# Attention's last masks on GpSimd, a root moved behind the exponentials, and the last two output tiles finished singly

### What does this kernel compute?

```python
def block(x):
    x = x + layernorm(attention(layernorm(x)))
    x = x + layernorm(experts(layernorm(x)))

def attention(x):
    q, k, v = split(x @ w_qkv + b_qkv)
    scores = q @ k.T / hd + slope * (pos_k - pos_q)
    scores = where(pos_k <= pos_q, scores, -inf)
    return softmax(scores) @ v @ w_proj + b_proj

def experts(x):
    scores = sigmoid(x @ gate_w.T)
    sel = top_k(scores + expert_bias, 2)
    routed = swiglu_of_expert(x[token] * score)     # grouped by expert
    shared = silu(x @ sw1.T) * (x @ sw3.T) @ sw2.T
    return shared.at[token].add(routed)
```

### What does the change do?

1. The last step's diagonal units are cut by GpSimd as in the other steps; the 32 mask matmuls go, with the mask's load. GpSimd's casts of the shared expert's weights and its multiplications of chunk 1's heads, which stood behind its cuts, are placed between them.
2. The root ahead of unit 20 is taken behind the last exponential, ahead of the last copy of attention's values.
3. In the list, the places of chunk 2 come before the root of chunk 3's second norm instead of behind a hidden unit, and one row of chunk 2 is scaled later; chunk 3's second transposed half is copied out by VectorE instead of ScalarE.
4. The last two tiles of the tail are summed, normalised and stored one by one.

```diff
...
 
 
 PROJ_AT = [2, 3, 4, 5]
-ROOTS_AT = [14, 20]
+ROOTS_AT = [14]
 
 
 def diagonal(v):
     _, qc, j = SCORE_UNITS[v]
     return j >= 4 * qc
-
-
-def cut_apart(it, v):
-    return it < STEPS - 1 and diagonal(v)
 
 
 def cuts(it, v):
...
 WEIGHTS_AT = {3: 2, 4: 1, 9: 2, 10: 1}
 WEIGHTS_FROM = 2 * 12
 HEADS_AT = {78: (0,), 79: (1,), 82: (2, 3)}
+SPLITS_AT = {(STEPS - 1) * BATCHES + 4: (0,), (STEPS - 1) * BATCHES + 5: (1,)}
+NEXT_AT = {(STEPS - 1) * BATCHES + 10: (0, 1)}
 PIECES_AT = table_batches()
 
 
...
         ("tr", 2, 1), ("hilo", 2), ("xs", 1, 0), ("proj", 3, 1), ("gate", 2), ("norm", 3, 0),
         ("root", 3, 0), ("norm", 3, 1), ("x1", 3),
         ("hid", 2, 0), ("logits", 2), ("high", 2, 0), ("pool low", 2, 0), ("xs", 1, 1), ("route", 2),
-        ("rows", 2, 0, 0, 3), ("norm", 3, 3), ("norm", 3, 4), ("root", 3, 1), ("norm", 3, 5),
-        ("hid", 2, 1), ("pos", 2), ("hid", 2, 2), ("high", 2, 1), ("rows", 2, 0, 3, 4), ("xs", 2, 0),
-        ("tr", 3, 0), ("tr", 3, 1), ("rows", 2, 1, 0, 2), ("hilo", 3), ("gate", 3), ("logits", 3),
+        ("rows", 2, 0, 0, 3), ("norm", 3, 3), ("norm", 3, 4), ("pos", 2), ("root", 3, 1),
+        ("norm", 3, 5), ("hid", 2, 1), ("hid", 2, 2), ("high", 2, 1), ("xs", 2, 0), ("tr", 3, 0),
+        ("tr", 3, 1), ("rows", 2, 0, 3, 4), ("rows", 2, 1, 0, 2), ("hilo", 3), ("gate", 3), ("logits", 3),
         ("high", 2, 2), ("rows", 2, 1, 2, 4), ("xs", 2, 1), ("route", 3), ("pos", 3), ("low", 2, 1),
         ("low", 2, 2), ("xs", 3, 0), ("xs", 3, 1), ("table",), ("hid", 3, 0), ("high", 3, 0),
         ("low", 3, 0), ("hid", 3, 1), ("high", 3, 1), ("low", 3, 1), ("hid", 3, 2),
...
 RING = 4
 LATE_ROWS = (16, 17, 18, 20, 21, 22, 23, 28, 29, 30, 31)
 ROWS_IN_FIRST = 7
+LAST_TR = ("tr", CHUNKS - 1, 1)
 G_PARTS = ((slice(0, P), slice(0, MT - 1)), (slice(0, MROWS[-1]), slice(MT - 1, MT)))
 
 
...
 
 TAIL = [("down", 0, 0), ("down", 0, 1), ("add", 0, 0), ("down", 1, 0), ("add", 0, 1), ("add", 1, 0),
         ("down", 1, 1), ("add", 1, 1), ("down", 2, 0), ("add", 2, 0), ("down", 2, 1), ("add", 2, 1),
-        ("down", 3, 0), ("add", 3, 0), ("down", 3, 1), ("add", 3, 1)]
+        ("down", 3, 0), ("add", 3, 0), ("down", 3, 1, 2), ("add", 3, 1, 2), ("down", 3, 1, 3),
+        ("add", 3, 1, 3)]
+FINALS = 2 * CHUNKS
+
 ON_POOL = 2 * CHUNKS - 1
 
 
...
                 if c + 2 < CHUNKS:
                     load_results(c + 2)
                 for h in range(2):
-                    store_y(c, h)
+                    if 2 * c + h < FINALS - 1:
+                        store_y(c, h)
                 if c + 2 < CHUNKS:
                     load_x1(c + 2)
+            for n, t in enumerate((2, 3)):
+                sp.wait_ge(f_out[0], FINALS + n)
+                sp.dma_start(out_chunks[CHUNKS - 1, :, t:t + 1, :], y_t[(CHUNKS - 1) % 2][:, t:t + 1, :]
+                             ).then_inc(y_stored[(CHUNKS - 1) % 2], 16)
             for n in range(2):
-                sp.wait_ge(y_stored[n], 16 * 2 * CHUNKS // 2)
+                sp.wait_ge(y_stored[n], 16 * (2 * CHUNKS // 2 + n))
 
 
         @block.gpsimd
         def _(pool):
-            pool.dma_start(future[:, :], future_in).then_inc(mask_in, 16)
             pool.dma_start(upper[:, :], upper_in).then_inc(upper_in_place, 16)
             pool.memset(ones_b[:, :], 1.0).then_inc(ones_set, 1)
             pool.memset(empty[:, :, :], 0.0).then_inc(ones_set, 1)
...
             def cut(g, n):
 
                 it, v = divmod(2 * g + n, NS)
-                if not cut_apart(it, v):
+                if not diagonal(v):
                     return
                 wait_alone(pool, b_exp, (it * NS + v) * 2 + 2)
                 block = probs[:, v % 4, :, 0:P]
...
                     normalise_group(c, g)
 
             no_weight = pool.to_reg(0.0)
-            for g in range((STEPS - 1) * BATCHES):
+            for g in range(STEPS * BATCHES):
                 it, b = divmod(g, BATCHES)
                 if g:
                     for n in range(2):
                         cut(g - 1, n)
                 for piece in PIECES_AT[g]:
                     alibi_piece(*piece)
-                if b == BIASES_AT and it + 1 >= 2:
+                if b == BIASES_AT and 2 <= it + 1 < STEPS:
                     biases(it + 1)
                 if g >= WEIGHTS_FROM:
                     for _ in range(WEIGHTS_AT.get(b, 0)):
...
                             routed_weights()
                 for group in HEADS_AT.get(g, ()):
                     normalise_group(0, group)
+                for k in SPLITS_AT.get(g, ()):
+                    pool.wait_ge(c_sraw[k], 16)
+                    pool.tensor_copy(s13_hi[:, k, :, :], s13_raw[k][:, :, :]).then_inc(c_shi, 1)
+                for group in NEXT_AT.get(g, ()):
+                    normalise_group(1, group)
             for n in range(2):
-                cut((STEPS - 1) * BATCHES - 1, n)
-            for k in range(2):
-                pool.wait_ge(c_sraw[k], 16)
-                pool.tensor_copy(s13_hi[:, k, :, :], s13_raw[k][:, :, :]).then_inc(c_shi, 1)
-            normalise_heads(1)
+                cut(STEPS * BATCHES - 1, n)
+            for group in range(2, GROUPS):
+                normalise_group(1, group)
             pool.wait_ge(b_pv, STEPS * NS)
             for u in PLAN:
                 if u[0] == "heads":
...
                 act.wait_ge(v_stored[s], 16 * CHUNKS)
             for it in range(STEPS):
                 act_step(it)
+            root(2)
             copy_out(STEPS - 1, 3)
 
 
...
 
             act.wait_ge(b_pv, STEPS * NS)
             for u in PLAN:
-                if u[0] == "tr":
+                if u[0] == "tr" and u != LAST_TR:
                     _, c, h = u
                     if c and h == 0:
                         act.wait_ge(c_use, used(("gate", c - 1)))
...
                 elif u[0] == "experts":
                     act_experts()
 
-            for n in range(2 * CHUNKS):
+            for n in range(FINALS - 1):
                 c, h = divmod(n, 2)
                 cols, t = slice(2 * h, 2 * h + 2), 2 * h + 1
                 act.wait_ge(f_chain, 3 * n + 2)
...
                     act.wait_ge(y_stored[c % 2], 16 * 2)
                 act.activation(y_t[c % 2][:, t, :], ps[:, tail_bank(c, t), :], ACT.Identity,
                                bias=nmr_c[:, t:t + 1], scale=rstd_c[:, t:t + 1]).then_inc(f_act, 1)
+
+            for n, t in enumerate((2, 3)):
+                c = CHUNKS - 1
+                act.wait_ge(f_chain, 3 * (FINALS - 1 + n) + 2)
+                act.activation(std_c[:, t:t + 1], var_c[:, t:t + 1], ACT.Sqrt).then_inc(f_std, 1)
+                if n == 0:
+                    act.wait_ge(f_nmr, FINALS)
+                    act.activation(y_t[c % 2][:, t, :], ps[:, tail_bank(c, t), :], ACT.Identity,
+                                   bias=nmr_c[:, t:t + 1], scale=rstd_c[:, t:t + 1]).then_inc(f_act, 1)
+
 
 
         @block.vector
...
                 dve.tensor_tensor(g_lo[0:r, m, :], g_c[0:r, m, :], g_hi[0:r, m, :],
                                   ALU.subtract).then_inc(c_glo, 1)
 
+            def last_transposed():
+                u = LAST_TR
+                dve.wait_ge(c_use, used(u))
+                for d in range(2, 4):
+                    last = dve.tensor_copy(xT[:, d, :], ps[:, bank(u) + d % 2, :])
+                last.then_inc(c_free[slot(u)], 1)
+
             def last_hilo():
                 c = CHUNKS - 1
                 dve.wait_ge(c_use, used(("hid", c - 1, MT - 1)))
...
                     dve.wait_ge(f_x1[c % 2], 32 * (c // 2 + 1))
                 wait_alone(dve, f_norm, n + 1)
                 last = dve.tensor_tensor(y[:, t, :], y[:, t, :], x1[:, t, :], ALU.add)
-                if n >= ON_POOL:
-                    dve.wait_ge(f_act, n + 1)
-                    last = dve.tensor_tensor(y[:, t + 1, :], y[:, t + 1, :], x1[:, t + 1, :], ALU.add)
                 last.then_inc(f_out[0], 1)
+
+            def tile_variance(n, t):
+                c = CHUNKS - 1
+                dve.wait_ge(f_sum, TT * c + t + 1)
+                dve.bn_stats(st_c[:, t, :], ps[:, tail_bank(c, t), :]).then_inc(f_chain, 1)
+                wait_alone(dve, f_chain, 3 * n + 1)
+                cc.link(dve, dve.bn_aggr(mv_c[:, t, :], st_c[:, t, :]))
+                dve.tensor_scalar(var_c[:, t:t + 1], mv_c[:, t, 1:2], EPS, None, ALU.add
+                                  ).then_inc(f_chain, 1)
+
+            def tile_inverse(n, t):
+                dve.wait_ge(f_std, n + 1)
+                dve.reciprocal(rstd_c[:, t:t + 1], std_c[:, t:t + 1]).then_inc(f_chain, 1)
+                dve.wait_ge(f_chain, 3 * n + 3)
+
+            def final_tiles():
+                c, n = CHUNKS - 1, FINALS - 1
+                y, x1 = y_t[c % 2], x1_t[c % 2]
+                tile_variance(n, 2)
+                tile_inverse(n, 2)
+                dve.scalar_tensor_tensor(out=nmr_c[:, 2:3], in0=mv_c[:, 2, 0:1], scalar=-1.0,
```

(47 more changed lines are left out.)

### What did one profiled run look like?

The page is one execution under the profiler, slowest core; times in us unless marked ns, Lnnn a source line. Parts: engine busy times, 40 slices in busy tenths (PEclk is TensorE's granted clock), DMA queues, the critical chain, the costliest instruction groups (busy, mean ns, idle before and its releaser), DMA issues. The chain is left out here.

```text
span 795.0 us, 14137 instructions
## 1 busy us (share of the span) xinstructions
PE 742.7 (93%) x4450; PEld 473.2 (60%) x4450; DVE 471.4 (59%) x1168; ACT 382.2 (48%) x748; POOL 345.4 (43%) x440
## 2 busy tenths in 40 slices
PE   4999999989999999999989999799999879999996
PEld 3888887745445555545545444356656657777674
DVE  5634447766666666666656511748588745555276
ACT  5222221126656565666656654733547944444321
POOL 5700041383564757566655501204265533454332
PEclk9999999979999999999999999999999999999999
DMA  8864769670536698989987142153545259999385
GB/s 285 255 233 160 245 221 273 201 176 12 109 68 135 110 167 153 167 146 168 263 155 148 43 145 89 41 176 115 189 151 188 101 166 202 223 223 234 99 267 227
DMA packets 114533, 133.81 MB, mean 168 GB/s; under 512 B 58400, under 2 KB 75680, under 8 KB 113952
## 3 DMA queue, kind: packets, MB, share of 16 engines
q1 hardware_dynamic: 95664, 104.67, 48.6%
q0 software_dynamic: 16688, 21.84, 12.8%
q10 hardware_dynamic: 2112, 6.42, 2.7%
HBM read 84.59 MB, written 50.87 MB: 170 GB/s over the span
## 5 line engine op out<-in xcount | busy, mean ns | idle before, releaser
L1406 DVE CUSTOM_DVE_ANT_0 ps<-ps,alibi 128x1024 f32<-128x1024 f32 (+7 forms) x256 | 191.7, 777 | 108.6 <-PE ps L1833 80.7
L1185 ACT ACTIVATE probs<-ps,key_bias 128x512 f32<-128x512 f32 (+3 forms) x384 | 193.2, 583 | 123.9 <-PE ps L1924 111.6
L994 POOL TENSOR_SCALAR alibi<-rel_b,slp 128x256 f32<-128x256 f32 x128 | 116.7, 922 | 135.8 <-DVE rowmax L1406 68.1
L1950 PE MATMUL ps<-probs,ones 128*32 128x512 f32 (+3 forms) x768 | 147.6, 505 | 0.0
L1950 PE MATMUL ps<-probs,v_st 128*32 128x512 f32 (+3 forms) x672 | 128.2, 502 | 0.2 <-ACT raw L1205 0.2
L1833 PE MATMUL ps<-k_st,q_st 96*128 96x512 f32 (+3 forms) x288 | 95.7, 386 | 10.6 <-DVE rowmax L1406 9.4
L1833 PEld LDWEIGHTS ps<-k_st,q_st 96*128 96x128 f32 x288 | 47.6, 188 | 66.5 <-DVE rowmax L1406 48.7
L1924 PE MATMUL ps<-q_st,k_st 98*128 98x512 f32 (+3 forms) x288 | 78.4, 361 | 5.3 <-ACT probs L1185 4.6
L1018 POOL TENSOR_SCALAR_AFFINE_SELECT probs<-probs 128x256 f32<-128x256 f32 x112 | 45.1, 406 | 87.1 <-ACT probs L1185 85.0
L1107 POOL DMA_INDIRECT results_by_token<-ro,sent_t x46 | 45.7, 993 | 58.5 <-ACT ro L1302 34.8
L1950 PEld LDWEIGHTS ps<-probs,v_st 128*32 128x32 f32 x672 | 34.1, 110 | 60.3 <-issue 38.9
(11 more groups left out here) (196 smaller groups left out, 1310.4 us busy)
## 6 DMA issues: line engine op xcount, KB each, us to landing
qk_split<-qk_out SPq DMA_DIRECT2D x32, 512.0 KB, 4.2
q_st<-qk_split SPq DMA_DIRECT2D x36, 256.0 KB, 4.3
k_st<-qk_split SPq DMA_DIRECT2D x36, 256.0 KB, 6.7
w13r<-in_w POOLq DMA_DIRECT2D x16, 352.0 KB, 5.8
v_rows<-v_out SPq DMA_DIRECT2D x16, 256.0 KB, 2.2
attended<-raw SPq DMA_DIRECT2D x16, 256.0 KB, 3.3
att_c<-attended SPq DMA_DIRECT2D x4, 1024.0 KB, 7.0
rec_c<-one_over_sums SPq DMA_DIRECT2D x32, 128.0 KB, 4.7
```

The source lines that it names most:

```text
L994: pool.tensor_scalar(alibi[h % 2][:, cols], rel_b[:, cols], slp[:, it % GROUPS, h:h + 1], None, ALU.mult).then_inc(b_alibi, 1)
L1185: act.activation(probs[:, v % 4, e, 0:width], ps[:, score_bank(v, e), 0:width], ACT.Exp, bias=key_bias[it % 2][:, 2 * pair + e, j - 4 * qc ...
L1406: dve.tensor_tensor_reduce(scores, scores, alibi[h % 2][:, S - width:S], 1.0, -3e38, ALU.add, ALU.max, rowmax[:, h, i:i + 1]).then_inc(b_m ...
L1950: last = pe.matmul(ps[row:row + HD, VALUE_BANK, q0 - CH * qc:CH], lhsT, probs[:, v % 4, e, 0:width], start=j == 0, stop=j == 4 * qc + 3, t ...
```

### What were the times without the change?

| what | value |
|---|---|
| median time, 3 runs | 799.01 us (797.29 to 799.24) |
| profiled execution: time, span | 796.7 us, 795.0 us |
| TensorE matmul busy | 742.7 us (93%) |
| VectorE busy | 471.4 us (59%) |
| ScalarE busy | 382.2 us (48%) |
| GpSimd busy | 345.4 us (43%) |

### What was expected?

The prediction took a chain that hops engines, not TensorE's work, as the bound. Root 6, routing 1 and tail 1.2 sum to 8.2 us off 799.0, giving 790.8 us, range 786.5 to 796.

### Did it help?

Run time stayed within half a per cent, down by 0.49%.

The changed kernel took 793.81 us (median of 7 runs, 790.92 to 795.6) against 799.17 us (7 runs, 797.29 to 800.43): a ratio of 0.9951, 95% interval 0.9928 to 0.9974. By the ratio it is 3.9 us faster (2.1 to 5.8), by the medians 5.4; 8.2 were forecast. The profiled execution took 794.24 us, its span is 792.5 us, and its mean granted clock is 0.978 of full speed (0.983 before).

The account below looks back on a forecast made before the run.

Parts of the forecast that it names:

- The root: Attention's end: ScalarE's second root behind the last exponentials lets chunk 1's projection start near 510.4 instead of 516.4, 6 us.
- The forecast place of what bounds it afterwards: Before chunk 1's projection: GpSimd cuts the last probabilities, then multiplies chunk 1's last two groups, 2.51 us; start near 510.4.
- Masks and cuts: Last step of attention: the 32 mask matmuls that go and the cuts that come count as zero together.
- From there TensorE leads with few gaps, so I expect this to last.: From chunk 1's projection on: TensorE leads with few gaps, so the 6 us gained ahead should last.
- Routing: GpSimd's row scatters: chunk 2's places come about 4 us earlier, chunk 3's scatters wait for its own places; 1 us left.
- the places, as the prediction read it: Routing: the places of chunk 2 start GpSimd's back-to-back scatters, 625.16 to 645.81; they come about 4 us earlier.
- Copying two pieces on VectorE only shortens what ScalarE does beside this: Routing: two pieces copied on VectorE only shorten ScalarE's work beside the scatter chain; no separate size given.
- The tail: After the last sum: one tile by itself saves half of 1.30 us statistics and a 0.68 us addition; 1.2 us with shorter store.

### Why the prediction had the direction right and twice the size

The kernel is faster, by 0.9951 or 3.9 us, because ScalarE's second square root no longer stands between the last exponentials and VectorE's variance: with that one edit alone in the old kernel the ratio is 0.9928 (5.7 us), and with the root alone put back into the changed kernel it is 0.9984, no longer to be told from 1. The time, 793.8 us, lay within the forecast range. The gain is less than half of the 8.2 us forecast, because the way from the start of chunk 1's projection to the last scatter took 132.3 us instead of 128.5, 3.9 us lost where the prediction had counted 1 us gained; with spare matmuls in TensorE's waits, which kept its clock full there, it took 128.3. Term by term:

- **The root, forecast 6 us: right in size, in part by luck.** With the root alone moved, the stretch from the first root to chunk 1's projection went from 20.28 to 14.76 us. Up to 1.7 us of these 5.5 are a stretch at half clock, which the old kernel had on its last values, behind a wait of 2.80 us, and which the kernel with the root alone did not have; the prediction has no such term. In the whole change the stretch shortened by 3.7 us only, to 16.63. The forecast place of what bounds it afterwards was right: the projection waited for GpSimd's last two multiplications (2.49 us from 508.47) and started at 511.1, where 510.4 was forecast.
- **Masks and cuts, forecast 0: small gains and costs that nearly cancel, as long as the clock is full.** Without the 32 mask matmuls the way from the first projected tile to the first root is 0.9 us shorter (29.60 to 28.67). The way from there to the projection is 0.7 us longer than with the root alone when spare matmuls fill TensorE's waits (15.45 against 14.76), and 1.9 us longer without them (16.63). In the four traces with the masks on GpSimd and no spare matmuls, a wait of 1.59 us is followed by a stretch at half clock that begins 1.4 to 1.8 us behind its end; in the two with mask matmuls the same wait is not. No run moves the masks alone, so that their matmuls had kept the clock up is not shown.
- **The step that failed: "From there TensorE leads with few gaps, so I expect this to last."** It did not last, because that step counted TensorE's work at one speed. The projection started 5.3 us earlier and was 1.7 us longer, at half clock. Chunk 3's transposes came 3.8 us earlier, and by the last scatter 1.4 us was left. In the profiled execution the granted clock was at half for stretches worth 1.7 us each at 498 to 502, 511 to 516 and 627 to 632; the old kernel had only the middle one, and there it fell on the last values instead of on the projection. Ahead of each stretch the changed kernel's TensorE had stood in waits of at most 2 us: 1.59 us at 494.9, 1.98 us at 509.1, and 1.58, 0.74 and 0.75 us between 622 and 627. With spare matmuls in these waits the clock stayed full, and the changed kernel came to a ratio of 0.9913 (6.9 us), while the old kernel with the same spare matmuls stayed at 1.0004 (its own wait of 2.80 us was not filled, and its one stretch at half clock stayed). So the clock takes about 3 of the 7.3 us between these two kernels, and two more stretches of 1.7 us are 3.4. The intervals of 0.9951 and 0.9913 overlap, so the size of that share rests on the traces more than on the times.
- **Routing, forecast 1 us gained: none gained, and in the traces 2.4 us lost.** Chunk 2's places did come early, and its first scatter followed at 617.6, 7.6 us earlier. (In the old kernel the last to release that scatter was ScalarE's scaled row, and not the places, as the prediction read it.) But the eight scatters of chunk 3 wait for chunk 3's ranks, and these came late. The step "Copying two pieces on VectorE only shortens what ScalarE does beside this" failed: with the copies VectorE's own splits start about 0.8 us later, TensorE waits a third time (0.75 us) ahead of the half hidden unit that stands before the ranks, and then runs it at half clock. From chunk 3's transposes to the last scatter it took 21.0 us before, 23.4 us changed, and 21.3 us with the routing part put back; with spare matmuls in the waits it took 21.8 us in the changed kernel and 21.5 in the old one. So at full clock the new order brings nothing, and the other 1.6 us went with the clock: it fell in this stage in all three traces with the new order and without spare matmuls, and in none of the three with the old order. In time this is not resolved: with the routing part put back the ratio was 0.9937, a shade better than the whole change, and the intervals overlap. It isn't the copies alone: with only these put back the kernel took 0.9972, with a longer wait ahead of the logits instead.
- **The tail, forecast 1.2 us: right.** From the first summed tile to the end it went from 39.9 to 38.6 us, and in the five kernels run with the new tail it is 38.6 to 38.8.

The Trainium skill (TensorE: Matmul & The Clock Gate, "What's actually happening") says that the array's clock has two states which its recent activity decides, and that they are judged on a rhythm of their own, not from the kernel's start. The traces agree with the two states: only the levels 0.50 and 1.00 occur inside these stretches. And the falls are not fixed by the program alone: the same kernel had mean clocks from 0.978 (793.0 to 795.6 us, five runs) to 0.982 (790.92 us). What remains open is which waits bring a fall in a given run: the old kernel waited 1.59 us at 496.6 and kept its clock, and with the copies put back on ScalarE a wait of 1.98 us ahead of the projection was followed by no fall, where the changed kernel's was.

### What carries over to other kernels?

When a gain moves waits about in a stage where TensorE already waits often, look at the granted clock by stretch and not only at the chain: a wait of one to two microseconds can cost 1.7 us more behind it, in work that stands on the path. Spare matmuls in the waits are a cheap experiment that tells lost clock from lost order, if they go into the wait that stands ahead of the fall: here the old kernel's wait of 2.80 us was left open, and its fall stayed. And in an engine that executes in order, first look for an instruction that waits for another engine ahead of work that doesn't need it: here moving that one line gave as much as the whole change.

### What did the runs show of the hardware?

Some of VectorE's instructions stand still while GpSimd works. In the kernel before, the variance of 128x4 values took 1.23 us where it takes 0.17 us in the changed kernel, and it ended as GpSimd's multiplications (504.90 to 507.41) did; four scalings took 3.84 us beside the first pair of multiplications and 1.92 us without them. Others are not held up: the last of the four statistics, beside the multiplications, took 0.68 us like those ahead of it. From VectorE's timeline of the kernel before:

```profile
496.56 3.84 DVE L1528 TENSOR_SCALAR y_c<-y_c,mv_c,rstd_c 128x512 f32<-128x512 f32 x4
...
503.16 2.47 DVE L1567 BATCH_NORM_STATS2 st_c<-x_c 128x6 f32<-128x512 f32 x4 [0.15 <-DVE x_c L1560]
...
506.20 1.23 DVE L1521 TENSOR_SCALAR var_c<-mv_c 128x4 f32<-128x4 f32 x1
```

The variance in the changed kernel, same view:

```profile
504.14 0.17 DVE L1538 TENSOR_SCALAR var_c<-mv_c 128x4 f32<-128x4 f32 x1
```

This stood on the path, since the root waited for that variance, and it is why the old place of the root cost less once GpSimd's order had changed. The Trainium skill (SBUF — State Buffer, "Who interferes with whom") says that the two engines share one pair of ports, and that an instruction which contends for it is held up until the other engine's whole instruction is over; the end at 507.4 of both agrees.

The clock also goes with part of the spread between executions of one kernel: the changed kernel with only the root put back took 797.4 us at a mean clock of 0.976 and 792.5 us at 0.986, with eight runs in between. It is not all of the spread: the kernel before took 793.8 and 799.1 us at the same 0.982.
